# Cross-attention block on one core: SyncE issues later masks right behind the queries, and two quarters of the key copies in pairs behind the masks of batches 6 to 9

## The chip, the core and the metric

The kernel runs on one core of a Trainium2 chip. A core has five engines that run side by side, each with its own in-order instruction stream: TensorE (PE) multiplies matrices, VectorE (DVE), ScalarE (ACT) and GpSimd (POOL) work on elements, and SyncE (SP) here does nothing but issue copies, which the core's 16 DMA engines carry out. The engines meet through semaphores. The metric is the time of one execution on the device in microseconds (us).

## What is computed

A cross-attention block with an MLP behind it, for 16 batches of 256 queries and 64 keys, 128 channels and 16 heads of width 8, all in 32-bit floats. Cut to its core:

```python
xq  = layer_norm(x, qn_w, qn_b)
ctx = layer_norm(context, cn_w, cn_b)
q = (xq @ q_w).reshape(B, N, H, D)
kv = (ctx @ kv_w).reshape(B, M, 2, H, D)
k, v = kv[:, :, 0], kv[:, :, 1]
attn = einsum('bnhd,bmhd->bhnm', q, k) * D ** -0.5
attn = where(xa_mask[:, None], -finfo.max, attn)
attn = softmax(attn, axis=-1)
out = einsum('bhnm,bmhd->bnhd', attn, v).reshape(B, N, C) @ proj_w + proj_b
x = x + out
h = layer_norm(x, n2_w, n2_b)
return x + gelu(h @ fc1_w + fc1_b) @ fc2_w + fc2_b
```

## The kernel before

The work goes by batch. All 16 batches' keys are made at the start, in two halves; each is split into a high and a low part (`khl`), so that products of the split parts keep the precision. For each batch the queries are normalised on ScalarE, transposed on PE, projected on PE and split into `qhl`, the high part by ScalarE (line 506) and the low part by VectorE (line 743).

Matmuls want these parts in another arrangement, with copies of them in four slots of 32 partitions, and this is made by copies from SBUF to SBUF, which SyncE issues in the order in which its program stands:

- `slots(b)` is five copies for batch b: one of the high part to `qm` (line 281), which with the mask makes the operand for the row maxima, and four to `qs` (line 284), the operand of the scores. It waits for the two parts of the queries.
- `next_mask(b)` waits until the scores of batch b - 4 are done (`t_mm`) and then copies the mask of batch b into `qm` (line 207). `qm` and `qs` have four buffers each.
- `key_slots(n)` is four copies of a quarter of the keys (batches 4n to 4n + 3) to `ks` (line 272), each adding to the semaphore `ks_loaded[n]`. Quarters 0 and 1 are issued early; quarter 2 stands behind `slots(4)`, quarter 3 behind `slots(5)`. From batch 6 on masks and queries come out of a loop with two passes of four batches.

GpSimd turns `ks` into two operands per batch, each the keys under a selection of heads: `km` for the maxima (line 368) and `kbd` for the scores (line 376). `prepare(b)` waits for the scores of batch b - 2, then makes `km` of batch b + 1 and `kbd` of batch b. Behind it come the values `vbd` (line 392) and the residual (line 362). Two such batches are a call of `two`; ahead of its loop, whose first work is `prepare(7)`, GpSimd waits for all four copies of quarter 2 and of quarter 3:

```python
two(2)
two(4)
pool.wait_ge(ks_loaded[2], 64)
pool.wait_ge(ks_loaded[3], 64)
with pool.Fori(0, (B - 8) // 2) as t:
    two(2 * t + 6)
```

PE's program is a turn per batch. Turn i does, in this order: two quarters of the scores of batch i, the transposes of the maxima of batch i + 1 (line 962), two quarters of the maxima's scores of batch i + 2 (`scores_for_max`, which waits for `km` and `qm` of batch i + 2), the third quarter of the scores, the transposes of the queries of batch i + 3 (line 936), a quarter for the maxima, the last quarter of the scores, the projection of the queries of batch i + 3, the last quarter for the maxima, then numerator and denominator of batch i - 1 and the output projection of batch i - 2. All matmuls but the transposes come from a helper and have line 903. After turn 14 the MLP follows in chunks of four tiles.

Of the kernel before, what the change touches and what calls it, by code (L numbers as in the profile page):

```python
# [35 lines left out]
B, N, M, C = 16, 256, 64, 128  # L36
# [25 lines left out]
def ds(start, size):  # L62
    return bass.ds(start, size)


def xattn_block(nc, x, ctx_in, mask, mask_t, weights, vecs, rows, ident_in, hsel_in, vsel_in,
                rsel_in, ident_m_in, out):
    stack = ExitStack()
    with stack:
# [3 lines left out]
        def sem(name):  # L73
            return stack.enter_context(nc.semaphore(name))
# [89 lines left out]
        cn_ready, ct_tr, ct_ready, ct_twice, k_mm, k_hi, k_split = (  # L164
            sem("cn_ready"), sem("ct_tr"), sem("ct_ready"), sem("ct_twice"), sem("k_mm"), sem("k_hi"), sem("k_split"))
# [11 lines left out]
        t_mm, exp_done, od_mm, rden_done, on_done, pj_mm, x1_done, st2_done = (  # L177
            sem("t_mm"), sem("exp_done"), sem("od_mm"), sem("rden_done"), sem("on_done"), sem("pj_mm"),
            sem("x1_done"), sem("st2_done"))
# [20 lines left out]
        def value(eng, v):  # L200

            return v if isinstance(v, int) else eng.snap(v)

        def copy_mask(eng, b, turn):

            at, pair = M * (turn % 2), value(eng, (b - turn % 2) // 2)
            eng.dma_start(
                qm[turn][RM:P, :, :].bitcast(F32),
                maskt[at:at + M, ds(pair, 1), :].bitcast(F32).to_broadcast([M, G, N]))\
                .then_inc(qm_loaded[turn], 16)  # L210
# [33 lines left out]
        @block.sync  # L244
        def _(sp):

            for par in range(2):
                sp.sem_inc(yo_free[par], 16)
            sp.dma_start(ident_m[RM:P, :], ident_m_in).then_inc(ld_i, 16)
            sp.dma_start(cs[:, :, :], ctx_in).then_inc(ld_c, 16)  # L250
            sp.dma_start(xs[:, 0:XC[1], :], x[:, 0:XC[1], :]).then_inc(ld_x[0], 16)
            sp.dma_start(vec[:, :], vecs).then_inc(ld_v, 16)
            sp.dma_start(ident[:, :], ident_in).then_inc(ld_v, 16)
            sp.dma_start(mkw[:, :, :], mask).then_inc(ld_k, 16)
            sp.dma_start(mktw[:, :], mask_t).then_inc(ld_t, 16)
            sp.dma_start(w[:, 0:W1], weights[:, 0:W1]).then_inc(ld_w, 16)
            sp.dma_start(xs[:, XC[1]:XC[2], :], x[:, XC[1]:XC[2], :]).then_inc(ld_x[1], 16)
            sp.dma_start(w[:, W1:WCOLS], weights[:, W1:WCOLS]).then_inc(ld_f, 16)
            sp.dma_start(xs[:, XC[2]:XC[3], :], x[:, XC[2]:XC[3], :]).then_inc(ld_x[2], 16)

            def slot_rows(s):

                return slice(0, R) if s == 0 else slice(R + s - 1, P, G - 1)

            def key_slots(n):


                cols = slice(256 * n, 256 * n + 256)
                for part, done in enumerate((k_hi, k_split)):
                    sp.wait_ge(done, n // 2 + 1)  # L270
                    for s in (part, part + 2):
                        sp.dma_start(ks[slot_rows(s), :, cols].bitcast(F32), khl[:, part, cols].bitcast(F32))\  # L272
                          .then_inc(ks_loaded[n], 16)

            def slots(b, turn):


                for part, done in enumerate((qhi_done, qlo_done)):
                    sp.wait_ge(done, b + 1)
                    if part == 0:  # L280
                        sp.dma_start(qm[turn][0:R, :, :].bitcast(F32), qhl[turn % 2][:, 0, :].bitcast(F32))\
                          .then_inc(qm_loaded[turn], 16)
                    for s in (2 * part, 2 * part + 1):
                        sp.dma_start(qs[turn][slot_rows(s), :, :].bitcast(F32), qhl[turn % 2][:, part, :].bitcast(F32))\  # L284
                          .then_inc(qs_loaded[turn], 16)


            sp.wait_ge(mask_ready, 1)
            for b in range(2):
                copy_mask(sp, b, b)  # L290
            key_slots(0)
            for b in range(2):
                slots(b, b)
            for b in range(2, 4):
                copy_mask(sp, b, b)
            slots(2, 2)
            key_slots(1)
            slots(3, 3)

            def next_mask(b, turn):  # L300

                sp.wait_ge(t_mm, value(sp, 4 * b - 12))
                copy_mask(sp, b, turn)

            next_mask(4, 0)
            slots(4, 0)
            key_slots(2)
            next_mask(5, 1)
            slots(5, 1)
            key_slots(3)  # L310
            next_mask(6, 2)
            with sp.Fori(0, B // 4 - 2) as t:
                for e in range(6, 10):
                    slots(4 * t + e, e % 4)
                    next_mask(4 * t + e + 1, (e + 1) % 4)
            slots(B - 2, 2)
            next_mask(B - 1, 3)
            slots(B - 1, 3)

            ov = out.rearrange("b (t p) c -> p (b t) c", p=P)  # L320

            def store(j, par):
                first, ready = value(sp, CH * j), value(sp, j + 1)
                sp.wait_ge(y_done, ready)
                sp.dma_start(ov[:, ds(first, CH), :], yo[par][:, :, :]).then_inc(yo_free[par], 16)

            with sp.Fori(0, NCH // 2 - 1) as t:
                store(2 * t, 0)
                store(2 * t + 1, 1)
            store(NCH - 2, 0)  # L330

            for half in range(2):
                sp.wait_ge(y_done, NCH + half)
                t = CH // 2 * half
                sp.dma_start(ov[:, NT - CH + t:NT - CH + t + CH // 2, :], yo[1][:, t:t + CH // 2, :])\
                  .then_inc(yo_free[1], 16)

            sp.wait_ge(yo_free[0], 16 * (NCH // 2) + 16)
            sp.wait_ge(yo_free[1], 16 * (NCH // 2) + 32)
# [904 lines left out]
```

## Time and profile before

| | us |
|---|---|
| median of three runs | 201.45 |
| lowest and highest run | 200.75 and 201.92 |
| the profiled execution, whole | 201.99 |
| its span, first to last instruction | 200.2 |
| PE busy | 173.1 (86%) |
| VectorE busy | 127.1 (64%) |
| ScalarE busy | 120.7 (60%) |
| GpSimd busy | 101.6 (51%) |

The rows further down come from the profile of that one execution. Times in them are microseconds from the start of the span. Busy shares average over stages of different kinds, so the rows that count are those of single stretches and single waits. In a row of the timeline the first number is the start and the second the length of the stretch of equal instructions, and the square bracket tells how long the engine sat idle before it and what ended that.

### The profile page before, as it was taken

How to read it: one execution, taken by the hardware profiler on the slowest of the kernel's cores; microseconds unless marked ns; L12 is line 12 of the kernel's file. 1: busy time of each engine (PE TensorE's matmuls, PEld its weight loads, DVE VectorE, ACT ScalarE, POOL GpSimd, SP SyncE). 2: the span in 40 equal slices, each digit the busy share in tenths (PEclk: the TensorE clock that was granted, in tenths of full speed). 3: DMA queues.
4: the chain of work that ended last, by engine and by line, in shares of the span. 5: the costliest groups of instructions: out<-in, count | busy, mean ns of one | idle time of the engine just before them, and what ended most of it. 6: DMA issues, size and time to landing. Idle time of an engine off the chain costs nothing.

```text
span 200.2 us, 4514 instructions
## 1 busy us (share of the span) xinstructions
PE 173.1 (86%) x1500; PEld 143.1 (72%) x1500; DVE 127.1 (64%) x350; ACT 120.7 (60%) x245; POOL 101.6 (51%) x86
## 2 busy tenths in 40 slices
PE   0045698979869999999999999889899999999984
PEld 0042478867667788777887778656788998999874
DVE  5589999946535796778867788658497434141111
ACT  6235668767717787777877766734888256336500
POOL 7502299588908777987779777320052022202200
PEclk9999799999969999999999999999999999999999
DMA  4997457565485546444536443000001011001112
GB/s 122 229 412 208 156 182 207 165 183 163 126 237 160 137 132 174 142 134 131 157 133 181 129 137 109 0 0 5 0 0 54 2 52 52 27 25 56 52 44 61
DMA packets 24112, 23.40 MB, mean 117 GB/s; under 512 B 2384, under 2 KB 22992, under 8 KB 23968
## 3 DMA queue, kind: packets, MB, share of 16 engines
q1 hardware_dynamic: 23936, 22.90, 38.5%
q0 software_dynamic: 160, 0.30, 0.9%
q8 instruction: 9, 0.15, 0.3%
q14 instruction: 7, 0.06, 0.1%
HBM read 4.32 MB, written 2.10 MB: 32 GB/s over the span
## 4 chain that ended last, share of the span: by engine, by line
PE 66%; DVE 16%; DMA 6%; SPq 5%; ACT 4%; issue 2%; DVEq 0%; ACTq 0%
PE bank L903 62%; DMA ident<-in_ident 4%; DVE stats L681 3%; DVE mc L751 2%; SPq L272 2%; DMA qm<-qhl 2%; PE bank L1106 2%; PE bank L936 1%; ACT pt L569 1%; SPq L284 1%; DVE allm L668 1%; PE bank L962 1%; DVE cn L711 1%; DVE mean L654 1%; DVE khl L737 1%
## 5 line engine op out<-in xcount | busy, mean ns | idle before, releaser
L751 DVE TENSOR_REDUCE mc<-bank 128x8 f32<-128x512 f32 x64 | 40.8, 680 | 5.2 <-PE bank L903 5.2
L368 POOL TENSOR_TENSOR km<-ks,hsel 32x1024 fp32r<-32x1024 f32 x16 | 30.1, 1883 | 27.5 <-PE bank L903 19.9
L569 ACT ACTIVATE pt<-bank 128x512 f32<-128x512 f32 x64 | 36.6, 598 | 5.5 <-PE bank L903 5.1
L903 PE MATMUL bank<-qs,kbd 128*128 128x256 f32 x128 | 34.7, 299 | 1.8 <-ACT vraw L549 0.6
L625 ACT ACTIVATE pt<-bank,b 128x512 f32<-128x512 f32 x32 | 21.7, 689 | 19.3 <-PE bank L903 19.2
L445 POOL TENSOR_TENSOR cs<-x,row 128x512 f32<-128x512 f32 x8 | 10.3, 1290 | 45.1 <-DVE cn L854 31.7
L903 PE MATMUL bank<-qm,rsel 128*128 128x256 f32 x128 | 32.5, 282 | 0.0
L903 PE MATMUL bank<-km,qm 128*128 128x256 f32 x128 | 28.0, 327 | 3.8 <-DMA qm<-qhl 2.6
L903 PEld LDWEIGHTS bank<-w,pt 128*128 128x128 f32 x256 | 29.7, 192 | 1.6 <-issue 1.0
L376 POOL TENSOR_TENSOR kbd<-ks,hsel 128x1024 fp32r<-128x1024 f32 x16 | 30.1, 1884 | 1.2 <-PE bank L903 1.2
L903 PE MATMUL bank<-w,pt 128*128 128x128 f32 x256 | 29.9, 275 | 0.9 <-DVE cn L854 0.9
L903 PEld LDWEIGHTS bank<-qs,kbd 128*128 128x128 f32 x128 | 24.5, 192 | 3.5 <-ACT pt L569 1.5
L903 PE MATMUL bank<-qs,w1hl 128*128 128x512 f32 x96 | 26.3, 409 | 0.8 <-DVE qs L846 0.8
L903 PEld LDWEIGHTS bank<-qm,rsel 128*128 128x128 f32 x128 | 24.6, 192 | 0.0
L903 PEld LDWEIGHTS bank<-km,qm 128*128 128x128 f32 x128 | 19.6, 196 | 6.2 <-issue 4.9
L903 PEld LDWEIGHTS bank<-qs,w1hl 128*128 128x128 f32 x96 | 16.8, 189 | 4.3 <-DVE qs L846 1.0
L759 DVE TENSOR_TENSOR x<-x,bank 128x256 f32 (+1 forms) x16 | 6.7, 420 | 18.0 <-PE bank L903 18.0
L854 DVE TENSOR_TENSOR cn<-bank,cs 128x512 f32<-128x512 f32 x7 | 4.8, 691 | 20.5 <-PE bank L903 20.5
L903 PE MATMUL bank<-pt,vbd 128*32 128x256 f32 x256 | 17.1, 385 | 0.4 <-DVE on L770 0.4
L903 PE MATMUL bank<-pt,vsel 128*32 128x256 f32 x256 | 16.8, 379 | 0.0
L515 ACT ACTIVATE lnd<-bank 128x256 f32<-128x256 f32 x16 | 6.1, 383 | 16.5 <-PE bank L903 14.5
L491 ACT ACTIVATE xn<-xs,shift,rstd 128x128 f32<-128x128 f32 (+1 forms) x32 | 14.1, 494 | 0.8 <-issue 0.5
(93 smaller groups left out, 269.6 us busy)
## 6 DMA issues: line engine op xcount, KB each, us to landing
qs<-qhl SPq DMA_DIRECT2D x64, 128.0 KB, 2.6
qm<-maskt SPq DMA_DIRECT2D x16, 256.0 KB, 3.3
ks<-khl SPq DMA_DIRECT2D x16, 128.0 KB, 2.8
qm<-qhl SPq DMA_DIRECT2D x16, 128.0 KB, 2.8
out<-cn SPq DMA_DIRECT2D x7, 256.0 KB, 2.3
xs<-in_x SPq DMA_DIRECT2D x2, 512.0 KB, 7.2
xs<-in_x SPq DMA_DIRECT2D x1, 1024.0 KB, 10.9
cs<-in_ctx SPq DMA_DIRECT2D x1, 512.0 KB, 3.7
```

Of the source, the lines that this page charges most:

```text
L368: nc.gpsimd.tensor_tensor(km[par][0:R, :, :, :], ks[0:R, :, ds(M * b, M)].bitcast(F32).unsqueeze(2).to_broadcast([R, G, HG, M]), hsel[0:R, ...
L376: nc.gpsimd.tensor_tensor(kbd[par][:, :, :, :], ks[:, :, ds(M * b, M)].bitcast(F32).unsqueeze(2).to_broadcast([P, G, HG, M]), hsel[:, :].u ...
L445: nc.gpsimd.tensor_tensor(x1b[par][:, :, :], x1[:, ds(CH * j, CH), :], row[:, 1:2, :].to_broadcast([P, CH, C]), ALU.add).then_inc(x1b_done, 1)
L491: last = nc.scalar.activation(xn[par][:, t, :], xs[:, ds(TB * b + t, 1), :].squeeze(1), ACT.Identity, bias=shift[:, ds(NC + TB * b + t, 1) ...
L515: nc.scalar.activation(lnd[:, :], nd[:, N:2 * N], ACT.Ln).then_inc(ln_done, 1)
L569: nc.scalar.activation(pt[par][:, 2 * k:2 * k + 2, :], t_bank[k % 2][:, :].rearrange("p (j n) -> p j n", j=2), ACT.Exp, scale=SCALE).then_ ...
L625: nc.scalar.activation(gl[par][:, k, :], s_bank[k][:, :], ACT.Gelu, bias=b1[:, k:k + 1])\
L681: last = nc.vector.bn_stats(stats[:, NC + t, :], xs[:, t, :])
L751: nc.vector.tensor_reduce(mc[par][:, t, RX + 8 * half:RX + 8 * half + 8], s_bank[k][:, :].rearrange("p (h m) -> p h m", m=M), AX.X, ALU.ma ...
L759: nc.vector.tensor_tensor(x1[:, ds(TB * b, TB), :], x1[:, ds(TB * b, TB), :], pj[:, 0:N].rearrange("p (t c) -> p t c", t=TB), ALU.subtract ...
L854: nc.vector.tensor_tensor(yo[par][:, :, :], t_bank[par][:, :].rearrange("p (t c) -> p t c", t=CH), x1b[par][:, :, :], ALU.add).then_inc(y_ ...
L903: return nc.tensor.matmul(o, lhsT, rhs, start=start, stop=stop, **kw)
```

## The change

Only SyncE's program changes. `key_slots` can now issue one of its two parts, which is two of the four copies. The masks and queries of batches 4 to 15 are issued in one written-out sequence, mask b and then queries b, in place of the loop. The four copies of quarter 2 no longer stand ahead of mask 5, and those of quarter 3 no longer ahead of mask 6: one pair each now stands between mask and queries of batches 6 and 7 (quarter 2) and of batches 8 and 9 (quarter 3). The waits ahead of copies stay as they are; the wait of `next_mask` is for a constant, as no loop register is left in it.

```diff
-            def key_slots(n):
+            def key_slots(n, parts=(0, 1)):
...
-                for part, done in enumerate((k_hi, k_split)):
-                    sp.wait_ge(done, n // 2 + 1)
+                for part in parts:
+                    sp.wait_ge((k_hi, k_split)[part], n // 2 + 1)
                     for s in (part, part + 2):
...
-                sp.wait_ge(t_mm, value(sp, 4 * b - 12))
+                sp.wait_ge(t_mm, 4 * b - 12)
                 copy_mask(sp, b, turn)
...
-            next_mask(4, 0)
-            slots(4, 0)
-            key_slots(2)
-            next_mask(5, 1)
-            slots(5, 1)
-            key_slots(3)
-            next_mask(6, 2)
-            with sp.Fori(0, B // 4 - 2) as t:
-                for e in range(6, 10):
-                    slots(4 * t + e, e % 4)
-                    next_mask(4 * t + e + 1, (e + 1) % 4)
-            slots(B - 2, 2)
-            next_mask(B - 1, 3)
-            slots(B - 1, 3)
+            for b in range(4, B):
+                next_mask(b, b % 4)
+                if 6 <= b < 10:
+                    key_slots(2 + (b - 6) // 2, (b % 2,))
+                slots(b, b % 4)
```

What SyncE issues before the change, from mask 4 to the first queries of the loop (`qm<-maskt` is a mask, `qm<-qhl` and `qs<-qhl` are the queries, `ks<-khl` the keys):

```order
L207 DMA qm<-maskt 64x4x256
L281 DMA qm<-qhl 32x4x256
L284 DMA qs<-qhl 32x4x256 x4
L272 DMA ks<-khl 32x4x256 x4
L207 DMA qm<-maskt 64x4x256
L281 DMA qm<-qhl 32x4x256
L284 DMA qs<-qhl 32x4x256 x4
L272 DMA ks<-khl 32x4x256 x4
L207 DMA qm<-maskt 64x4x256
```

The first four key copies stand ahead of mask 5 and queries 5, the second four ahead of mask 6.

What SyncE issues in the changed kernel, from mask 5 to queries 7, with the numbers of its instructions:

```order
27 L207 DMA qm<-maskt 64x4x256
28 L281 DMA qm<-qhl 32x4x256
29 L284 DMA qs<-qhl 32x4x256 x4
30 L207 DMA qm<-maskt 64x4x256
31 L272 DMA ks<-khl 32x4x256 x2
32 L281 DMA qm<-qhl 32x4x256
33 L284 DMA qs<-qhl 32x4x256 x4
34 L207 DMA qm<-maskt 64x4x256
35 L272 DMA ks<-khl 32x4x256 x2
36 L281 DMA qm<-qhl 32x4x256
37 L284 DMA qs<-qhl 32x4x256 x4
```

Mask 5 (27) and queries 5 (28, 29) come directly behind queries 4; the key copies of quarter 2 have moved behind mask 6 (31) and mask 7 (35).

The same for batches 8 and 9, where quarter 3 goes:

```order
38 L207 DMA qm<-maskt 64x4x256
39 L272 DMA ks<-khl 32x4x256 x2
40 L281 DMA qm<-qhl 32x4x256
41 L284 DMA qs<-qhl 32x4x256 x4
42 L207 DMA qm<-maskt 64x4x256
43 L272 DMA ks<-khl 32x4x256 x2
44 L281 DMA qm<-qhl 32x4x256
45 L284 DMA qs<-qhl 32x4x256 x4
```

The last two key copies (43) have moved from ahead of mask 6 to behind queries 8 (40, 41) and mask 9 (42).

## Rows read from the trace of the kernel before

**Rows 1.** The page, part 4: shares of the chain of waits.

```profile
PE 66%; DVE 16%; DMA 6%; SPq 5%; ACT 4%; issue 2%; DVEq 0%; ACTq 0%
PE bank L903 62%; DMA ident<-in_ident 4%; DVE stats L681 3%; DVE mc L751 2%; SPq L272 2%; DMA qm<-qhl 2%; PE bank L1106 2%; PE bank L936 1%; ACT pt L569 1%; SPq L284 1%; DVE allm L668 1%; PE bank L962 1%; DVE cn L711 1%; DVE mean L654 1%; DVE khl L737 1%
```

**Rows 2.** Busy time by stretch, turns 3 to 6 of PE.

```profile
core 0: us, PE busy (x) PEld busy (x) DVE busy (x) ACT busy (x) POOL busy (x), PEclk, DMA share, GB/s
...
53.07:63.43 10.36, 7.78 (x70) 6.44 (x68) 5.05 (x11) 4.90 (x12) 5.06 (x5) 0.84 0.69 186
63.43:69.72 6.29, 6.29 (x70) 5.16 (x68) 4.75 (x11) 4.76 (x12) 5.16 (x5) 1.00 0.55 151
69.72:76.09 6.37, 6.37 (x69) 5.15 (x68) 4.77 (x11) 4.88 (x12) 4.99 (x5) 1.00 0.49 145
76.09:82.54 6.45, 6.45 (x70) 5.15 (x68) 4.86 (x11) 4.79 (x12) 5.14 (x5) 1.00 0.51 144
```

**Rows 3.** PE's timeline, around the stall of turn 3.

```profile
54.09 0.38 PE L962 MATMUL bank<-ident,mc 128*128 128x128 f32 x2
57.05 1.22 PE L903 MATMUL bank<-km,qm 128*128 128x256 f32 x4 [2.58 <-DMA qm<-qhl]
```

**Rows 4.** Busy time and clock by microsecond behind the stall; columns as in rows 2.

```profile
56.00:57.00 1.00, 0.00 (x0) 0.00 (x0) 0.00 (x0) 0.00 (x0) 0.00 (x0) 0.78 0.99 249
57.00:58.00 1.00, 0.95 (x4) 0.96 (x5) 0.12 (x1) 0.00 (x0) 0.00 (x0) 0.50 0.75 236
...
59.00:60.00 1.00, 1.00 (x7) 1.00 (x6) 0.17 (x1) 0.42 (x2) 0.00 (x0) 0.51 0.67 227
60.00:61.00 1.00, 1.00 (x8) 0.91 (x7) 0.69 (x1) 0.91 (x2) 0.41 (x1) 1.00 0.59 145
```

**Rows 5.** SyncE's timeline: key copies of quarter 2, queries 5.

```profile
48.09 4.12 SPq L272 DMA_DIRECT2D ks<-khl  x4
...
52.96 0.61 SPq L281 DMA_DIRECT2D qm<-qhl  x1
```

**Rows 6.** ScalarE's timeline: high part of queries 5.

```profile
50.69 0.38 ACT L506 ACTIVATE qhl<-bank 128x256 fp32r<-128x256 f32 x1
```

**Rows 7.** One line's instructions: queries to qm (L281), from issue to landing.

```profile
DMA to landing us min/median/max: 2.8/2.8/4.2
```

**Rows 8.** The same for key copies; issue ns min/median/max, first and last start.

```profile
L272 SPq DMA_DIRECT2D ks<-khl x16: 547/602/2182, 18.7 to 58.4; - x16
...
DMA to landing us min/median/max: 2.3/2.8/4.2
```

**Rows 9.** SyncE's timeline, masks and queries 8 and 9.

```profile
71.20 0.66 SPq L207 DMA_DIRECT2D qm<-maskt  x1
74.13 0.56 SPq L281 DMA_DIRECT2D qm<-qhl  x1
74.73 2.54 SPq L284 DMA_DIRECT2D qs<-qhl  x4
77.50 0.66 SPq L207 DMA_DIRECT2D qm<-maskt  x1
80.58 0.56 SPq L281 DMA_DIRECT2D qm<-qhl  x1
```

**Rows 10.** GpSimd's timeline: km 5; km 8; residual of that turn.

```profile
50.18 1.88 POOL L368 TENSOR_TENSOR km<-ks,hsel 32x1024 fp32r<-32x1024 f32 x1 [0.83 <-PE bank L903]
...
73.33 1.88 POOL L368 TENSOR_TENSOR km<-ks,hsel 32x1024 fp32r<-32x1024 f32 x1 [1.38 <-PE bank L903]
...
77.72 0.73 POOL L362 TENSOR_TENSOR x<-xs,pb 128x256 f32 x1
```

**Rows 11.** PE's timeline, turn 6: transposed maxima, maxima of batch 8, scores.

```profile
77.12 0.38 PE L962 MATMUL bank<-ident,mc 128*128 128x128 f32 x2
77.45 0.73 PE L903 MATMUL bank<-km,qm 128*128 128x256 f32 x4
...
79.30 0.28 PE L903 MATMUL bank<-qm,rsel 128*128 128x256 f32 x1
```

## Prediction, made before the changed kernel was run

> **What bounds the kernel now.** I read the shares of the chain of waits first [rows 1]: TensorE (PE) holds 66% of the span and the attention matmuls of one line 62%. The reader is to see that a stretch of PE time taken away or added between 55 us and the end of the attention comes through to the end nearly one to one. Then the table by stretches [rows 2], one row for each turn of PE's loop (turn i holds the scores of batch i). Turns 4, 5 and 6 take 6.29, 6.37 and 6.45 us and PE is busy in all of it; turn 3 takes 10.36 us and PE is busy for 7.78. So one turn of this kind is 4.0 us too long, and the others have nothing that a queue could give back. PE's timeline [rows 3] shows what turn 3 waits for: after the transposed maxima at 54.09 us nothing runs until 57.05, 2.58 us of idle time put down to the copy of the queries qm. The rest of the 4.0 us is the clock: in the stretches of one microsecond [rows 4] the granted clock falls to 0.50 (1.2 GHz) behind the stall and is back at 1.00 (2.4 GHz) by 60 us. Busy time of turn 3 is 7.78 against 6.37, so the low clock costs 1.41 us, and 2.58 + 1.41 = 3.99.
>
> Why the queries were late stands in SyncE's timeline [rows 5]. The queries of batch 5 were ready when ScalarE ended the pass at 50.69 + 0.38 = 51.07 us [rows 6], but SyncE had begun four key copies at 48.09 and worked on them for 4.12 us, then issued mask 5, and came to the queries at 52.96; they landed 3.87 us later.
>
> **The change, part by part.** Part one: the key copies of quarter 2 (batches 8 to 11) leave the place between queries 4 and mask 5. Mask 5 is then issued at about 48.1 (it waits for the scores of batch 1, two turns back), SyncE is free by 48.8, and queries 5 go out at 51.1, right when they are ready. A query copy for the maxima lands 2.8 us after its issue as the median [rows 7]: 51.1 + 2.8 = 53.9. PE needs it behind the transposes, at about 54.3. So the 2.58 us and the low clock behind it go: a gain of 4.0 us. If the copy took 3.9 us as it did here, it would land at 55.0, some 0.7 us of waiting would be left, and the gain would be 3.3. I take 4.0, since the mask and keys that were in flight beside it are gone. What is late next there? GpSimd's keys for batch 5 are done at 50.18 + 1.88 = 52.06 [rows 10], before 54.3, so nothing.
>
> Part two: the eight key copies stand in pairs behind masks 6, 7, 8 and 9. A pair costs SyncE 2 x 0.60 = 1.2 us [rows 8]. In this trace it would fit ahead of the queries each time: mask 8 goes out at 71.20, ends at 71.86, a pair would end at 73.1, and queries 8 are issued at 74.13 [rows 9]. Behind mask 9 (77.50) there is room up to 80.58. So the pairs delay no queries and cost nothing on SyncE; if that cover failed it would be up to 1.2 us for each of four batches, less the some 0.5 us by which the queries are early.
>
> Part three, and here is the price: who waits for the keys. GpSimd waits for all four copies of quarter 2 and all four of quarter 3 before its loop, and the first thing in that loop is preparing key operand km of batch 8 (line 368) and kbd of batch 7. Today the last of these copies is issued at about 58.4 and has landed at about 61.2; GpSimd starts km 8 at 73.33, when the scores of batch 5 end [rows 10]. After the change the last pair stands behind mask 9, and mask 9 may not be issued before those same scores are done, and in the queue not before queries 8, whose last issue ends at 74.73 + 2.54 = 77.27. Times in this trace's frame (all of it moves forward by the 4.0 us of part one, the differences don't): mask 9 at 77.3, ended at 78.0; first key copy 78.0 to 78.6, second issued at 78.65; landing 2.8 us later [rows 8], 81.45. GpSimd then makes km 8 in 1.88 us: 83.35. PE wants km 8 at 77.45, behind the transposes of turn 6 [rows 11]. In this trace it is ready at 73.33 + 1.88 = 75.21, so 2.2 us of slack cover the first part of the delay of 8.1 us, and the new stall is 83.4 + 0.05 - 77.45 = 6.0 us. The landing ranges from 2.3 to 4.2 us [rows 8], which makes the stall 5.5 to 7.4.
>
> A stall of 6.0 us is longer than the 2.58 us behind which the clock fell, so I charge the low clock again: 1.4 us as in turn 3 [rows 2]. Its bounds: nothing, if the clock came back during the stall, and 2.5 us, if nearly the whole of the rest of turn 6 (5.1 us from 77.45 to 82.54 at full speed) ran at half speed for twice as long. I take 1.4, the only row of this kind.
>
> Is there a second stall? From the start of km 8 to the end of the residual GpSimd takes 77.72 + 0.73 - 73.33 = 5.1 us [rows 10], so it is through at 81.5 + 5.1 = 86.6. Its next batch waits for the scores of batch 6, which end at 79.6 [rows 11] + 7.4 = 87.0 with the delay. Km 9 is then ready at 89.0, and PE asks for it at about 83.7 + 7.4 = 91.1. It fits with 2 us to spare, so the delay is paid once. VectorE and ScalarE wait with PE and have slack in every turn.
>
> Part four: SyncE's loop of two passes is written out. This takes away the 0.23 us between the end of queries 8 and mask 9 (77.27 to 77.50), on no critical place today, and is already in the 77.3 above. Longer code may meet an issue that takes 2.18 us instead of 0.60, as one key copy does in this trace [rows 8]; if it fell between queries 8 and the last key copy, it would add 1.6 us. I take none and keep it for the top of the range.
>
> **The sum.** -4.0 + 6.0 + 1.4 = +3.4 us. The profiled execution took 201.99 us (span 200.2 and 1.8 around it), which becomes 205.4; it lies 0.5 above the median of the runs, 201.45, and against that the forecast is 204.9 us. A measurement of this kernel tells about 0.5%, 1.0 us, from no change.
>
> The row says 2.8 us from a key copy's issue to its landing [rows 8]. The Trainium skill, "DMA: Bandwidth & Descriptors", on the two cost components of a DMA, gives a fixed part of about 2.0 us plus the bytes over 436 GB/s; for 128 KB that is an estimate of 2.3 us, the low end of the same row, and the sum by it would be +2.9 instead of +3.4. The trace has the duration, so the sum goes by 2.8.
>
> **The rivals.** One: the wait of GpSimd isn't late, so only part one counts. That needs the last key copy to land by about 75.4 in this frame, which gives 201.45 - 4.0 = 197.5 us. For it speaks that this trace shows no wait of GpSimd for keys after the first; against it, that the queue is in order and queries 8 end 1.9 us after that point. A gain of this sign, or of part of it, gets 8%.
>
> Two: the two parts cancel to within 0.5%. The new stall with its clock would have to cost 3.0 to 5.0 us; the landing at its shortest gives 5.5 without any clock loss. 5%.
>
> Three, the dearer side: GpSimd doesn't catch up, since its turn is 5.1 us of work in 6.3, and batch 9 stalls too. It decides when km 9 ends after 91.1, which needs 2 us more of delay than worked out; with the slow issue of 2.18 us and a landing of 4.2 the first stall grows by 3.0 and the second begins: 204.9 + 3.0 = 207.9 and more. 7%.
>
> Four: the change doesn't do what it says, queries 5 still being late for a reason that the key copies hid. The candidates are GpSimd's km 5 and the mask, both done before 54.3; then the loss would be 3.3 to 4.0 larger, 208.2 to 208.9. 3%.
>
> **How the numbers follow.** My forecast of slower by a stall before batch 8 gets 77%, rivals three and four 10%, two 5%, one 8%. Slower by over 0.5%: 0.87; within 0.5%: 0.05; faster: 0.08. Range: low is the sum with the shortest landing (-0.5) and no cost of the clock (-1.4), which is 203.0, and 0.2 for the spread of the runs: 202.8. High is the gain at 3.3 (+0.7), the clock at its bound (+1.1), and of the landing's excess of 1.4 or the slow issue's 1.6 the larger part of one (+1.1): 207.8. It leaves rivals one, two and most of three and four outside.
>
> **What would show it.** In the profile after: turn 3 in 6.3 to 6.5 us, with no idle time on qm and the clock at 1.00 there. SyncE issuing queries 5 at 51.1. GpSimd idle for some 8 us before km 8, released by the copy ks, some 77.5 us into the span (81.5 less 4.0). PE idle for about 6 us in turn 6, released by GpSimd's km, and a clock of 0.50 in part of what follows. Turn 7 again at 6.3 us. GpSimd's wait ended by PE instead, at about 69.3 us, would prove me wrong; so would idle time of PE in turn 3.

## The result, and the profile after

The changed kernel took 208.3 us, the median of four runs (207.62 to 208.94), against 201.38 of the kernel before (its median of four runs): 1.0345 times as long, with a 95% interval of 1.0291 to 1.0399. It is slower, by 6.9 us. The forecast was 204.9, with 202.8 to 207.8: sign and place of the loss were right, the size was half of what came.

The profiled execution took 208.94 us, its span 207.1. This is the time of PE's turns, from one pair of transposed maxima to the next (the starts of the rows of line 962 before, 953 after, in PE's timeline), so that a row holds what the engine lost in that turn:

| turn | before, us | after, us | difference |
|---|---|---|---|
| 1 | 7.08 | 8.58 | +1.50 |
| 2 | 6.63 | 6.38 | -0.25 |
| 3 | 10.37 | 6.30 | -4.07 |
| 4 | 6.28 | 6.28 | 0.00 |
| 5 | 6.38 | 7.36 | +0.98 |
| 6 | 6.44 | 15.14 | +8.70 |
| 7 to 13 and what leads to turn 1 | | | +0.1 |

The sum is +7.0 us, which is the difference of the two profiled executions (208.94 - 201.99). Where [rows 3] showed PE idle for 2.58 us in turn 3, the next operation now follows within its usual gap. Two later waits have come instead. PE's timeline of the changed kernel, the operation behind the transposes in turn 5, and the transposes and the operation behind them in turn 6:

```profile
69.30 0.73 PE L894 MATMUL bank<-km,qm 128*128 128x256 f32 x4 [0.86 <-DMA qm<-qhl]
...
75.42 0.38 PE L953 MATMUL bank<-ident,mc 128*128 128x128 f32 x2
82.81 1.22 PE L894 MATMUL bank<-km,qm 128*128 128x256 f32 x4 [7.01 <-POOL km L359]
```

The second wait is the large one: 7.01 us, ended by GpSimd's `km`. GpSimd's timeline answers to [rows 10]:

```profile
68.54 0.71 POOL L353 TENSOR_TENSOR x<-xs,pb 128x256 f32<-128x256 f32 x1
80.69 1.88 POOL L359 TENSOR_TENSOR km<-ks,hsel 32x1024 fp32r<-32x1024 f32 x1 [11.44 <-DMA ks<-khl]
...
86.78 1.88 POOL L359 TENSOR_TENSOR km<-ks,hsel 32x1024 fp32r<-32x1024 f32 x1 [0.99 <-PE bank L894]
```

GpSimd sat idle for 11.44 us, and what ended that is no longer PE but a key copy. The next `km` (86.78) waits for PE again: the delay is paid once. SyncE's timeline, which answers to [rows 5] and [rows 9], for queries 5 and from the end of queries 6 to the last key pair:

```profile
49.66 0.64 SPq L207 DMA_DIRECT2D qm<-maskt  x1
52.49 0.56 SPq L281 DMA_DIRECT2D qm<-qhl  x1
...
59.38 3.73 SPq L284 DMA_DIRECT2D qs<-qhl  x4
63.16 0.64 SPq L207 DMA_DIRECT2D qm<-maskt  x1
63.84 1.53 SPq L272 DMA_DIRECT2D ks<-khl  x2
65.41 0.61 SPq L281 DMA_DIRECT2D qm<-qhl  x1
66.06 2.56 SPq L284 DMA_DIRECT2D qs<-qhl  x4
68.66 0.64 SPq L207 DMA_DIRECT2D qm<-maskt  x1
69.34 1.60 SPq L272 DMA_DIRECT2D ks<-khl  x2
72.42 0.55 SPq L281 DMA_DIRECT2D qm<-qhl  x1
73.02 2.55 SPq L284 DMA_DIRECT2D qs<-qhl  x4
75.61 0.64 SPq L207 DMA_DIRECT2D qm<-maskt  x1
76.30 1.61 SPq L272 DMA_DIRECT2D ks<-khl  x2
```

The last pair begins at 76.30, behind queries 8 and mask 9, as worked out. From there the chain of waits runs, in order of time:

```profile
76.95 3.30 DMA ks<-khl
80.25 0.02 issue
...
80.66 0.06 POOLq L367
80.72 1.86 POOL km L359
82.58 0.23 issue
82.81 0.58 PE bank L894
```

Three sizes can be read here: 3.30 us from the last copy's issue to its landing, 0.47 us from the landing (80.25) to `km` (80.72), in which GpSimd's queue works through instructions at the head of its loop (rows POOLq, of which the last is shown), and 0.23 us from the end of `km` to PE. The third part of the loss is the clock. Busy time and granted clock of the changed kernel in turn 6 and in single microseconds of it:

```profile
core 0: us, PE busy (x) PEld busy (x) DVE busy (x) ACT busy (x) POOL busy (x), PEclk, DMA share, GB/s
...
74.39:89.68 15.29, 8.28 (x70) 6.93 (x69) 5.13 (x11) 5.04 (x13) 8.00 (x6) 0.78 0.29 81
79.00:80.00 1.00, 0.00 (x0) 0.00 (x0) 0.00 (x0) 0.00 (x0) 0.00 (x0) 0.83 0.38 126
80.00:81.00 1.00, 0.00 (x0) 0.00 (x0) 0.00 (x0) 0.00 (x0) 0.31 (x1) 0.50 0.00 0
...
85.00:86.00 1.00, 1.00 (x7) 1.00 (x6) 0.23 (x1) 0.65 (x2) 0.79 (x2) 0.50 0.00 0
86.00:87.00 1.00, 1.00 (x7) 0.95 (x6) 0.46 (x1) 0.59 (x2) 0.22 (x1) 0.75 0.00 0
```

The clock fell to 0.50 (1.2 GHz) in the stall and stayed there for 3.7 us of work behind it. PE is busy for 8.28 us in this turn instead of 6.45 [rows 2], so the clock costs 1.83 us.

### The profile page after: what moved, and what is told of

It is laid out like the page before. It is cut to its first block, busy times and chain, and to the rows that moved or that the text cites. A ratio compares the mean times of both kernels' runs of the same rounds, so it can differ in the third digit from the quotient of the medians.

```text
span 207.1 us, 4485 instructions
## 1 busy us (share of the span) xinstructions
PE 175.4 (85%) x1500; PEld 145.5 (70%) x1500; DVE 127.3 (61%) x350; ACT 120.8 (58%) x245; POOL 101.5 (49%) x86
## 4 chain that ended last, share of the span: by engine, by line
PE 69%; DVE 13%; DMA 7%; ACT 4%; SPq 3%; issue 2%; POOL 1%; POOLq 0%; DVEq 0%; ACTq 0%
PE bank L894 64%; DMA ident<-in_ident 3%; DVE mc L742 2%; DVE stats L672 2%; DMA qm<-qhl 2%; PE bank L927 2%; DMA ks<-khl 2%; PE bank L1097 2%; PE bank L953 1%; DVE cn L702 1%; SPq L272 1%; POOL km L359 1%; ACT pt L560 1%; DVE mean L645 1%; DVE x L750 1%
## 5 line engine op out<-in xcount | busy, mean ns | idle before, releaser
L894 PE MATMUL bank<-qs,kbd 128*128 128x256 f32 x128 | 35.6, 305 | 1.7 <-ACT vraw L540 0.6
L894 PE MATMUL bank<-km,qm 128*128 128x256 f32 x128 | 28.7, 333 | 8.9 <-POOL km L359 7.0
L894 PE MATMUL bank<-qm,rsel 128*128 128x256 f32 x128 | 33.5, 288 | 0.0
L894 PEld LDWEIGHTS bank<-km,qm 128*128 128x128 f32 x128 | 20.2, 200 | 10.8 <-issue 9.8
L894 PEld LDWEIGHTS bank<-qs,kbd 128*128 128x128 f32 x128 | 25.2, 197 | 3.4 <-ACT pt L560 1.4
L894 PEld LDWEIGHTS bank<-qm,rsel 128*128 128x128 f32 x128 | 25.3, 198 | 0.0
L489 ACT ACTIVATE xt<-bank 128x256 f32<-128x256 f32 x16 | 6.1, 383 | 15.0 <-PE bank L927 14.8
```

The lines of the kernel that those rows point to most:

```text
L489: nc.scalar.activation(xt[:, :], misc[:, 0:N], ACT.Copy).then_inc(xt_done, 1)
L894: return nc.tensor.matmul(o, lhsT, rhs, start=start, stop=stop, **kw)
```

## The experiments

The theory: GpSimd's wait for all eight key copies, ahead of its loop, decides, through the last copy's place in SyncE's queue (7.0 us), and the clock adds what it loses behind the stall. The rivals: key pairs ahead of queries cost time in every turn; written-out code slows SyncE; the low clock is not a consequence of the stall. Where the edit is shown without more, the base is the changed kernel.

**The loop written out, keys where they were.**

```diff
             for b in range(4, B):
                 next_mask(b, b % 4)
-                if 6 <= b < 10:
-                    key_slots(2 + (b - 6) // 2, (b % 2,))
                 slots(b, b % 4)
+                if b in (4, 5):
+                    key_slots(b - 2)
```

> The key copies stand where they stood before the change (quarter 2 behind queries 4, quarter 3 behind queries 5); only SyncE's loop is written out. If the cost of the change lies in GpSimd's wait for keys, this is the kernel before: 201.4 us, within 0.7, with the stall of 2.6 us on the queries of batch 5 in turn 3. If written-out code makes SyncE's issues slow enough to hold up PE, it is 1 to 2 us slower, 202.5 to 203.5, with idle time of PE on qm in a later turn.

Measured: 200.76 us (200.04 to 202.77), 0.9974 of the kernel before, interval 0.992 to 1.0027. Written-out code costs nothing that can be told. But turn 3 took 8.69 us here and not 10.37: the wait was 0.4 us shorter, and the clock stayed at 1.00 behind it:

```profile
57.10 0.74 PE L894 MATMUL bank<-km,qm 128*128 128x256 f32 x4 [2.17 <-DMA qm<-qhl]
```

The four matmuls took 0.74 us; those of [rows 3], in the same place, took 1.22. So nearly the same wait comes with a low clock or without.

**GpSimd's wait split.**

```diff
             pool.wait_ge(ks_loaded[2], 64)
+            two(6)
+            two(8)
             pool.wait_ge(ks_loaded[3], 64)
-            with pool.Fori(0, (B - 8) // 2) as t:
-                two(2 * t + 6)
+            with pool.Fori(0, 2) as t:
+                two(2 * t + 10)
```

> The changed kernel, with GpSimd's wait for quarter 3 of the keys moved behind the preparation of batches 6 to 9 (it needs quarter 3 for batch 12 first). If that wait is the cost, its idle time of 11.4 us before km of batch 8 and PE's idle time of 7.0 us in turn 6 with the low clock behind it go (8.85 us of turn 6), and what is left is the gain of 4.05 us in turn 3 less about 1.0 us in turn 5: 198.3 to 199.5 us. If the cost is the pairs of key copies ahead of queries, or the order on SyncE in general, the time stays at 205 us or more.

Measured: 199.39 us (197.98 to 200.36), 0.9884, interval 0.9846 to 0.9923. SyncE's program is that of the changed kernel, and the loss is gone, with a gain over the kernel before in its place. GpSimd's `km` of batch 8 is again released by PE:

```profile
70.77 1.89 POOL L359 TENSOR_TENSOR km<-ks,hsel 32x1024 fp32r<-32x1024 f32 x1 [1.77 <-PE bank L896]
```

Turn 6 took 6.38 us; turns 4, 5 and 7 took 6.56, 6.83 and 6.61, 0.3 to 0.55 us above the 6.28 of an undisturbed turn.

**Every pair one batch earlier, GpSimd's wait untouched.**

```diff
-                if 6 <= b < 10:
-                    key_slots(2 + (b - 6) // 2, (b % 2,))
+                if 5 <= b < 9:
+                    key_slots(2 + (b - 5) // 2, ((b - 5) % 2,))
```

> The changed kernel with every pair of key copies one batch earlier: behind masks 5 to 8 in place of 6 to 9. GpSimd's wait is untouched. The last pair then doesn't stand behind the scores of batch 5 and the queries of batch 8: second copy issued at about 70.0 us of the profile of the changed kernel, landed at 73.3, km of batch 8 ready at 75.6, when PE asks for it at 75.7. If the stall is decided by that one place in the queue, it shrinks from 7.0 us to under 0.5 and the time is 198 to 200 us. If the sum of key copies ahead of queries is the cost, nothing much changes against the changed kernel: 206 to 208.

Measured: 200.79 us (199.48 to 202.2), 0.9972, interval 0.993 to 1.0014. GpSimd still waits for keys, but only for 4.48 us, and turn 6 takes 6.45 us, with no stall: the delay ends just inside the slack. The time missed the expected 198 to 200 by a little. One pair now stands ahead of queries 5, and one of its issues was a slow one, 2.92 us for the pair; turn 3 has 1.03 us of waiting on `qm`, turn 5 has 1.19.

```profile
75.08 1.88 POOL L359 TENSOR_TENSOR km<-ks,hsel 32x1024 fp32r<-32x1024 f32 x1 [4.48 <-DMA ks<-khl]
```

**Quarter 3 back ahead of mask 6.**

```diff
-                if 6 <= b < 10:
-                    key_slots(2 + (b - 6) // 2, (b % 2,))
+                if b in (6, 7):
+                    key_slots(2, (b % 2,))
                 slots(b, b % 4)
+                if b == 5:
+                    key_slots(3)
```

> The changed kernel with the four copies of quarter 3 back behind queries 5, ahead of mask 6; quarter 2 stays in pairs behind masks 6 and 7. The last pair is landed before the scores of batch 5 end, so GpSimd doesn't wait for keys. But mask 6 and its pair now run some 2.5 us later, to about 60.6, and queries 6, ready at 58.8, land at 63.4 to 64.0 where PE wants them at 62.0: a stall of 1.5 to 2 us in turn 4, perhaps with a low clock behind it. Gain of turn 3 stays: 201.4 - 4.05 + 1.5 to 3.4 = 199 to 201 us. If copies ahead of queries cost nothing, 197.5 us.

Measured: 202.86 us (200.97 to 203.98), 1.0062, interval 1.0016 to 1.0108, above the upper end of 201. GpSimd doesn't wait for keys, and the stall is back on the queries, one turn later than before the change. PE's and SyncE's timelines:

```profile
64.15 0.81 PE L896 MATMUL bank<-km,qm 128*128 128x256 f32 x4 [2.05 <-DMA qm<-qhl]
```

```profile
55.61 2.54 SPq L272 DMA_DIRECT2D ks<-khl  x4
58.19 0.64 SPq L207 DMA_DIRECT2D qm<-maskt  x1
58.87 1.45 SPq L272 DMA_DIRECT2D ks<-khl  x2
60.37 0.60 SPq L281 DMA_DIRECT2D qm<-qhl  x1
```

Queries 6 were issued at 60.37 and took 3.6 us to land. Turn 4 took 10.09 us, with a low clock behind 2.05 us of waiting, turn 6 another 0.83 us of waiting. The expectation had the first of these, but not the second, and it took the whole 4.05 us for the gain in turn 3.

**The changed kernel once more.** Nothing is edited.

> The changed kernel once more, for a second profile. In its first profile turn 1 took 8.58 us with the clock at 0.50 behind a wait of 1.03 us; in the profiles of the kernel before and of four others that turn took 7.07 to 7.58 at a clock of 1.00, with the same code and the same wait. If that low clock is chance, turn 1 is 7.0 to 7.6 here and turns 5 and 6 are again about 7.4 and 15 us; the time 207 to 208.5. If the change brings it about, turn 1 is 8.5 again.

Measured: 209.29 us (208.5 to 210.02), 1.0375, interval 1.028 to 1.0469. Turn 1 took 7.67 us at a clock of 1.00, so the low clock of turn 1 is chance and not the change. Turn 5 took 7.07 and turn 6 16.19 us: a wait of 7.13 and a clock that was low for longer. It is still at 0.50 a microsecond after it had returned in the first profile:

```profile
87.00:88.00 1.00, 1.00 (x11) 0.55 (x13) 0.31 (x1) 0.72 (x3) 1.00 (x1) 0.50 0.02 8
88.00:89.00 1.00, 1.00 (x24) 0.54 (x20) 0.71 (x2) 0.42 (x2) 1.00 (x2) 0.88 0.07 26
```

Turn 6 is 9.8 us above a plain 6.4, of which 7.1 is the wait; the clock costs 2.7 here and 1.8 in the first profile.

**PE's loop written out, and the stall filled.** The first is the base of the second:

```diff
-            steps(pe, step)
+            for i in range(B - 1):
+                step(i, i % 4)
```

> The changed kernel with PE's loop over turns 2 to 9 written out, as the base for the next. Nothing else is changed: the time of the changed kernel, 207 to 209 us, with the wait of 7 us for km of batch 8 in turn 6 and a clock of 0.50 behind it.

```diff
                 if k == 0:
+                    if isinstance(b, int) and b == 8:
+                        pe.wait_ge(s_red, 4 * (b - 1) + 1)
+                        for _ in range(7):
+                            mm(s_bank[0][:, :], ident[:, :], w[:, 0:512], True, True)
                     pe.wait_ge(km_done, b + 1)
```

> The kernel above with seven extra matmuls (identity by weights, 128x512, about 0.86 us each, 6.0 us together) put into the stall of turn 6, ahead of the wait for km of batch 8; their result is overwritten. They delay nothing, as GpSimd's km comes 7.0 us behind the transposes. If the low clock behind the stall comes from PE's idleness, PEclk stays at 1.00 through turn 6 and the turn takes 13.3 us instead of 15.1: 1.5 to 1.9 us less than the kernel above. If the clock's part was wrongly charged, the two are the same.

Measured: 208.22 us (205.9 to 210.07), 1.036, interval 1.0248 to 1.0472, without the extra matmuls, and 206.91 (205.08 to 208.17), 1.0211, interval 1.0089 to 1.0332, with them. Spreads and intervals overlap, so the medians can't tell the two apart, and each profile has chance low clocks elsewhere (turn 1 took 8.96 us in the second). So the turn itself is what to read: 14.54 us without, at 0.50 behind the wait, and 13.82 with. PE's timeline of the one without, then PE's timeline and the clock of the filled one:

```profile
80.25 1.22 PE L894 MATMUL bank<-km,qm 128*128 128x256 f32 x4 [6.79 <-POOL km L359]
```

```profile
75.41 6.17 PE L894 MATMUL bank<-w,ident 128*128 128x512 f32 x14
82.88 0.74 PE L894 MATMUL bank<-km,qm 128*128 128x256 f32 x4 [1.30 <-POOL km L359]
```

```profile
75.40:83.00 7.60, 6.30 (x17) 2.60 (x16) 1.45 (x5) 1.08 (x3) 2.06 (x2) 1.00 0.38 105
83.00:89.00 6.00, 6.00 (x64) 4.89 (x65) 3.37 (x7) 3.49 (x9) 6.00 (x5) 1.00 0.21 66
```

With PE at work through the wait, which GpSimd still ends, the clock stays at 1.00. One profile would be thin, but all the runs say the same: averaged over the span, the granted clock was 0.991 to 0.999 in the four runs with the stall filled, and 0.957 to 0.983 in the twelve with the stall left idle (eight of the changed kernel and four of this base). The low clock follows from PE's idleness. The saving in the turn is 0.7 us and not 1.5 to 1.9: the first matmuls that need `km` came 7.7 us behind the transposes here and 7.2 there, which takes 0.5 of it (one of the last two key copies took 1.92 us to issue here), and the base lost only 1.3 us to the clock this time.

**All of quarter 3 behind mask 8.**

```diff
-                if 6 <= b < 10:
-                    key_slots(2 + (b - 6) // 2, (b % 2,))
+                if b in (6, 7):
+                    key_slots(2, (b % 2,))
+                if b == 8:
+                    key_slots(3)
```

> The changed kernel with all four copies of quarter 3 behind mask 8, ahead of queries 8; quarter 2 stays behind masks 6 and 7. The last copy no longer waits behind queries 8 and mask 9 (3.15 and 0.69 us of SyncE). In the frame of the changed kernel's profile the four end at about 72.4, where queries 8 are ready, so queries 8 lose nothing; the last copy lands 3.9 us earlier, at about 76.4, km of batch 8 is ready at 78.6 and the stall is 3.1 us instead of 7.0, with or without a low clock behind it (1.4 to 1.9 us): 208.3 - 3.9 = 204.4, down to 202.5 without it. If the stall isn't decided by the place of the last copy in the queue, it stays at 7 us.

Measured: 202.93 us (201.45 to 204.91), 1.0065, interval 1.0017 to 1.0112. Taking queries 8 and mask 9 out of the way of the last copy has cut the wait from 7.0 to 2.4 us:

```profile
76.80 0.90 PE L896 MATMUL bank<-km,qm 128*128 128x256 f32 x4 [2.38 <-POOL km L361]
```

This is the price of a place in the queue: behind queries 8 and mask 9 instead of ahead of queries 8, 4.6 us more for PE. Here too the clock was low behind the wait, and turn 6 took 10.42 us.

**Copies one by one behind masks 4 to 11, wait split.**

```diff
-                if 6 <= b < 10:
-                    key_slots(2 + (b - 6) // 2, (b % 2,))
+                if b < 12:
+                    key_slots(b // 4 + 1, (b % 2,), b % 4 // 2)
```

(The third argument picks one of the two copies of a part; GpSimd's wait is split as above.)

> The changed kernel with GpSimd's wait split as in the kernel with the split wait, and the eight key copies one by one behind masks 4 to 11 instead of in pairs behind masks 6 to 9. The last copy of quarter 2 stands behind mask 7 and is landed by about 67 us, before km of batch 8 is begun at 69 to 71. If the rest of the loss with the split wait (0.3 to 0.6 us in turns 4, 5 and 7) comes from two key copies in flight beside the queries, half of them costs less: 0.3 to 1.0 us under 199.4, so 198.4 to 199.1. If it does not, 199.4 again.

Measured: 199.10 us (198.9 to 199.44), 0.9866, interval 0.9817 to 0.9915: the lowest median of all, though it can't be told from 199.39. It lies at the upper edge of the range for half the cost, so it doesn't decide whether fewer keys beside the queries cost less. Turn 5 still took 6.86 us. In SyncE's timeline one of the four issues behind queries 6 was slow, and queries 7 were issued right behind mask 7 and its key:

```profile
59.19 4.10 SPq L284 DMA_DIRECT2D qs<-qhl  x4
63.33 0.64 SPq L207 DMA_DIRECT2D qm<-maskt  x1
64.01 0.61 SPq L272 DMA_DIRECT2D ks<-khl  x1
64.86 0.66 SPq L281 DMA_DIRECT2D qm<-qhl  x1
```

**The kernel before once more.** Nothing is edited.

> The kernel before once more, for a second profile. Turn 3 holds a wait for queries 5 of 2.2 to 2.6 us; in the first profile the clock fell to 0.50 behind it (turn of 10.37 us), in the kernel that only has the loop written out it did not (8.69 us). Either is possible here, which says how much of the 4.05 us of gain in turn 3 a median holds. Time 201.4, ratio 1.00.

Measured: 201.97 us (200.27 to 203.55), 1.0002, interval 0.9956 to 1.0047. Turn 3 took 10.07 us, with 2.11 us of waiting and a low clock. Of three profiles with the keys in their old place the clock fell in two; turn 3 holds 4.1, 3.8 and 2.4 us above 6.3, on average 3.4.

**Pairs behind the queries, wait split.**

```diff
                 next_mask(b, b % 4)
-                if 6 <= b < 10:
-                    key_slots(2 + (b - 6) // 2, (b % 2,))
                 slots(b, b % 4)
+                if 5 <= b < 9:
+                    key_slots(2 + (b - 5) // 2, ((b - 5) % 2,))
```

> Split wait, and the pairs of key copies behind queries 5 to 8, ahead of the next mask, instead of behind a mask and ahead of queries. If a pair costs by the order on SyncE, the queries no longer have it ahead of them, no turn loses, and the time is 198.3 to 198.8. If it costs by the bytes in flight beside the queries, nothing is gained, as the mask now goes out 1.5 us later in its place: 199.4 to 200.0.

Measured: 199.19 us (198.45 to 199.56), 0.986, interval 0.9794 to 0.9925, between the two expectations. Turns 3, 4 and 6 took 6.31, 6.29 and 6.37 us and lost nothing, turn 5 took 7.64, again with slow issues behind queries 6 (4.02 us for four). With or without keys directly ahead of them, queries 7 are the ones that come late. This doesn't decide between order and bytes in flight.

## Why the prediction was wrong

By its own steps:

- **Part one, the gain of 4.0 us in turn 3: right in mechanism, too large against a median.** Queries 5 were issued at 52.49, when they were ready (the forecast's 51.1 and the 1.4 us by which this execution was behind since turn 1), and turn 3 took 6.30 us, 4.07 less. But 1.4 us of the 4.0 was the low clock behind the old wait, and it doesn't come every time. Against three profiles the gain is 3.4 us, just above the 3.3 that the prediction gave as its least.
- **Part two, "the pairs delay no queries and cost nothing on SyncE": wrong.** A pair took 1.43 to 1.61 us of SyncE behind a mask, not 1.2. More than that, the queries behind mask and keys landed later: queries 7 took 3.67 us in the chain of the first profile, and 3.7 in the second, where they were issued with no delay at 64.94, against the 2.8 of [rows 7]. That the copies in flight beside them are the reason is argued and not shown. PE waited 0.86 and 0.56 us for them. In the first profile a slow issue (3.73 us for the four copies of queries 6) came on top, and queries 7 went out 0.36 us after they were ready (64.64 + 0.41 = 65.05 on ScalarE). The term is +1.0 and +0.7 us where the sum had none, and the range neither (+0.4 and +0.3 in the two profiles with PE's loop written out, which have the same program on SyncE).
- **Part three, the new stall before batch 8: right in place, cause and number of times, 1.0 us too small.** The forecast was 6.0, the chain shows 7.01: 0.5 from the landing (3.30 us; the median of [rows 8] was over copies that mostly stood behind queries, not behind a 256 KB mask; in the last experiment, with the pairs behind queries again, they landed in 2.4 to 3.0 us), 0.4 from GpSimd's way from the landing through the head of its loop to `km`, which had been left out, and 0.2 from `km` to PE (0.23 for 0.05). With the wait split it is gone, with four copies further ahead it is 2.4 us, one batch earlier it is nothing. The first two rivals are thereby refuted, and the third too: batch 9 waited for nothing. The fourth, that queries 5 are late after all, had given 208.2 to 208.9, and the time lies there; but turn 3 has no idle time, so that number came true without its mechanism.
- **The low clock behind it: right that it comes, too small.** 1.8, 2.7 and 1.3 us in three profiles of this stall (the last with PE's loop written out), on average 1.9, where I took the 1.4 of turn 3. The upper bound of 2.5 was passed once. The filled stall shows that PE's idleness brings it.
- **Part four, the written-out loop: right.** Nothing can be measured of it alone. A slow issue like the one that I kept for the top of the range came behind queries 6 in the first profile, and is part of turn 5's loss there.
- **Not in the sum: turn 1.** It took 1.5 us more in the first profile, from a low clock behind a wait of 1.03 us; among the thirteen profiles, all with the same code for PE there, it was so in two. The wait itself ran from 1.03 to 1.64 us, also in the kernel before.

Put together with the sizes measured: -3.4 + 0.8 + 7.0 + 1.9 = +6.3 us, where the medians say +6.9 in one comparison and 1.0375 x 201.5 - 201.5 = +7.6 in the other. The rest, 0.6 to 1.3 us, stays open; a low clock by chance, as the one of turn 1, is of that size. The range had room for three of the misses, and they stayed inside it: the gain (3.4 against a least of 3.3), the clock (1.9 against 2.5) and the landing (0.5 more against 1.1). What it had no room for is the two steps put at nothing or nearly so: the queries behind the pairs (+0.8), and the way from the landing to `km` and from `km` to PE (+0.6). Together they are 1.4 us, and the median came out 0.5 above the range.

## What to carry to other kernels

When copies move back in a queue, look for who waits for the last of them, and note that a wait ahead of a loop asks for everything the loop will ever need: split here, it turned +3.5% into -1.2%, with SyncE's program untouched. Price a moved copy with the landing of one that stands behind the same neighbours, and add the consumer's own restart. A stall of a few microseconds on PE is dearer than its length, and its price is a spread and not one number.

## What the runs showed that I had not expected

- The clock behind a wait of 2.0 to 2.6 us fell in four of five profiles with such a wait (turn 3 of the kernel before twice, turn 4 with quarter 3 early, turn 6 with four copies behind mask 8) and stayed at 1.00 in one (the loop written out). Behind turn 1's wait of only 1.0 to 1.6 us it fell in two of thirteen. Behind the three unfilled stalls of about 7 us it cost 1.3 to 2.7 us.
- An issue of SyncE that takes 0.6 us can take 1.0 to 1.7 us more: the four copies of queries 6 took 2.54, 3.73, 4.10 and 4.02 us in different runs. Ten of the thirteen profiles have an issue of 1.63 to 2.27 us between 45 and 80 us, and in each of the ten the DMA view has a load of instructions (queue q8) in the same few microseconds; that it is the cause isn't shown. In all three profiles with the keys in their old place the slow issue was one of the four ahead of queries 5 (4.12, 3.64 and 3.60 us in place of 2.54). So an estimated 1.1 to 1.6 us of the wait that the change removed was the slow issue, and not the four copies as such.
- The queries' copy to `qm`, 128 KB within SBUF, lands in 2.8 us as a rule and took 3.4 to 4.2 us where a mask of 256 KB and key copies were issued right ahead of it. One took 4.1 us with neither near (queries 8, with quarter 3 early), so these neighbours aren't the only reason.
